# Graph attention with row and column tiles: rows weighed in odd steps, low parts shared out anew between VectorE and GpSimd

## The edit

The pool steps turn from even to odd, so GpSimd makes the low part of a column tile in odd steps and VectorE in even ones (one step later, between the two drains). The weighing of a row moves from the end of its seventh step to the middle of its eighth, and keeping its result one step on, to the start of the step. In the output stage the low parts of the first four tiles move from GpSimd to VectorE, the normalisation is cut in two halves with the high part a step later, and the first two aggregation groups come two steps later. Two stores of heads come one step later.

```diff
--- before.py
+++ after.py
@@ -8,7 +8,7 @@
 ROW_TILES = 8
 STREAMED_ROWS = (2, 5, 7)
 FIRST_COLS = 5
-TO_EXP, TO_HI, TO_LOW, TO_TURN_HI, TO_TURN_LO, TO_WEIGH, TO_KEEP = 1, 2, 3, 3, 4, 6, 7
+TO_EXP, TO_HI, TO_LOW, TO_TURN_HI, TO_TURN_LO, TO_WEIGH, TO_KEEP = 1, 2, 3, 3, 4, 7, 8
 OUT_STEP = 16
 OUT_ORDER = (8, 9, 10, 11, 0, 1, 2, 3, 12, 13, 14, 15, 4, 5, 6, 7)
 GROUPS = (2, 0, 3, 1)
@@ -131,7 +131,7 @@
     RESTORE_DIAG = {18: 2, 22: 3}
 
     def pool_step(s):
-        return s % 2 == 0
+        return s % 2 == 1
 
     def lo_count(n):
 
@@ -380,6 +380,7 @@
         row_kept = sem("row_kept")
         wo_split = sem("wo_split")
         o_hi_ready = sem("o_hi_ready")
+        o_lo_dve = sem("o_lo_dve")
         o_lo_pool = sem("o_lo_pool")
         ot_filled = sem("ot_filled")
         ot_act = sem("ot_act")
@@ -489,9 +490,9 @@
                         turn_high(r)
                     for n in loads_at(g):
                         load_mask(n)
-                    if s == 14 and h < H - 1:
+                    if s == 15 and h < H - 1:
                         store_head(h, 0)
-                    if s == 6 and h >= 1:
+                    if s == 7 and h >= 1:
                         store_head(h - 1, 1)
                     if s == 10 and h < H - 1:
                         store_head(h, CB0)
@@ -558,7 +559,7 @@
                 par, cols = h % 2, slice(i * HALF, (i + 1) * HALF)
                 pool.wait_ge(aux_done, job("proj", h, i) + 1)
                 if h >= 1:
-                    pool.wait_ge(lo_pool, lo_count(ST * (h - 1) + 2 + 2 * i))
+                    pool.wait_ge(lo_pool, lo_count(ST * (h - 1) + 1 + 2 * i))
                 if i == 0 and h > 1:
                     pool.wait_ge(scores_ready, (h - 1) * ST)
                 done = half_done(h, i)
@@ -590,14 +591,14 @@
                         g_.tensor_tensor(prob_lo(n), prob(s), prob_hi(n), ALU.subtract).then_inc(lo_pool, 1)
                     if h < H - 1 and s in (2, 4):
                         pack_second(h + 1, s // 2 - 1)
-                    for k in splits_at(s) if h == H - 1 else ():
+                    for k in splits_at(s) if h == H - 1 and s >= OUT_STEP + OUT_BUFS - OUT_AHEAD else ():
                         pool.wait_ge(o_hi_ready, k + 1)
                         g_.tensor_tensor(o_parts(k)[:, HK:2 * HK], kept(k), o_parts(k)[:, 0:HK],
                                          ALU.subtract).then_inc(o_lo_pool, 1)
 
             pool.wait_ge(late_loaded, 48)
             for n in range(NB):
-                pool.wait_ge(g_norm, n + 1)
+                pool.wait_ge(g_norm, 2 * n + 2)
                 b = GROUPS[n]
                 rows = x2[:, b * TB:(b + 1) * TB, :]
                 g_.tensor_tensor(rows, rows, bias.rearrange("p (o d) -> p o d", o=1).to_broadcast([P, TB, D]),
@@ -678,18 +679,24 @@
                 act.wait_ge(var_ready, 4 + n)
                 a.activation(root[:, cols], ve[:, cols], ACT.Sqrt).then_inc(root_ready, 1)
 
-            def normalise(n):
+            def normalise(n, half):
 
                 act.wait_ge(rstd_ready, 3 + n)
                 if n >= 2:
                     act.wait_ge(g_ready, n - 1)
-                for u in range(TB):
+                for u in range(half * TB // 2, (half + 1) * TB // 2):
                     k = GROUPS[n] * TB + u
                     last = a.activation(g_f(n)[:, u * D:(u + 1) * D], x2[:, k, :], ACT.Relu,
                                         bias=shift[:, k:k + 1], scale=rstd[:, k:k + 1])
                 last.then_inc(g_norm, 1)
-                act.wait_ge(g_norm, n + 1)
-                act.wait_ge(o_lo_pool, 2 * n + 2)
+
+            def high_g(n):
+
+                act.wait_ge(g_norm, 2 * n + 2)
+                if n < 2:
+                    act.wait_ge(o_lo_dve, 2 * n + 2)
+                else:
+                    act.wait_ge(o_lo_pool, 2 * n + 2 - OUT_BUFS)
                 a.activation(g_split[:, n * TB:(n + 1) * TB, 0, :],
                              g_f(n).rearrange("p (t d) -> p t d", d=D), ACT.Copy).then_inc(g_hi, 1)
 
@@ -722,10 +729,14 @@
                     if s == 22:
                         act.wait_ge(lo_dve, H * ST // 2)
                         act.wait_ge(lo_pool, H * ST // 2)
-                    if s in (22, 26, 30):
-                        normalise((s - 22) // 4)
+                    if s in (22, 23, 26, 27, 30, 31):
+                        normalise((s - 22) // 4, (s - 22) % 4)
+                    if s in (24, 28, 32):
+                        high_g((s - 24) // 4)
             block_roots(3)
-            normalise(3)
+            for half in range(2):
+                normalise(3, half)
+            high_g(3)
             for q in range(NB):
                 act.wait_ge(agg_done, q + 1)
                 a.activation(agg_sb(q), agg_ps(q).rearrange("p b c -> p (b c)"), ACT.Copy).then_inc(agg_ready, 1)
@@ -970,6 +981,10 @@
                 if k == 0:
                     dve.wait_ge(resident_stored, 16 * len(RESIDENT))
                 v.tensor_copy(o_parts(k)[:, 0:HK], kept(k)).then_inc(o_hi_ready, 1)
+                if k < OUT_BUFS:
+                    dve.wait_ge(o_hi_ready, k + 1)
+                    v.tensor_tensor(o_parts(k)[:, HK:2 * HK], kept(k), o_parts(k)[:, 0:HK],
+                                    ALU.subtract).then_inc(o_lo_dve, 1)
 
             def residual(k):
 
@@ -1049,8 +1064,8 @@
                     newton_rsqrt(dis[:, :], deg_root[:, :], deg[:, :], newton[:, :])
                 if s in (21, 25, 29):
                     scales((s - 21) // 4)
-                if s in (23, 27, 31):
-                    low_g((s - 23) // 4)
+                if s in (25, 29, 32):
+                    low_g((s - 24) // 4)
 
             def low(n):
 
@@ -1062,14 +1077,12 @@
                 for s in range(LAST_STEPS if last else ST):
                     n = ST * h + s
                     jobs = JOBS_AT[n] if s < ST else []
+                    for r in rows_at(n, TO_KEEP):
+                        keep_row(r)
                     for one in jobs[0:1]:
                         drain(*one)
-                    if 1 <= s <= ST and not pool_step(s - 1):
+                    if 1 <= n <= H * ST and not pool_step((n - 1) % ST):
                         low(n - 1)
-                    elif s == 0 and h >= 1:
-                        low(n - 1)
-                    for r in rows_at(n, TO_KEEP):
-                        keep_row(r)
                     for one in jobs[1:2]:
                         drain(*one)
                     if LAG <= s < ST + LAG and (s - LAG) % MP == MP - 1:
@@ -1283,7 +1296,10 @@
                 last.then_inc(w1_tr, 1)
 
             def transpose_heads(k):
-                pe.wait_ge(o_lo_pool, k + 1)
+                if k < OUT_BUFS:
+                    pe.wait_ge(o_lo_dve, k + 1)
+                else:
+                    pe.wait_ge(o_lo_pool, k - OUT_BUFS + 1)
                 if k == 0:
                     pe.wait_ge(aux_done, ROWS_DONE)
                 if k >= 2:
@@ -1328,7 +1344,7 @@
                 for k in range(group * TB, (group + 1) * TB):
                     aggregate(q, k)
 
-            IN_LOOP = {24: (0, 0), 25: (1, 0), 28: (0, 1), 29: (1, 1)}
+            IN_LOOP = {26: (0, 0), 27: (1, 0), 30: (0, 1), 31: (1, 1)}
 
             for h in range(H):
                 last_one = h == H - 1
@@ -1341,6 +1357,8 @@
                         fill(*one)
                     if s < ST:
                         scores(h, s, 1)
+                    for r in rows_at(n, TO_WEIGH):
+                        weigh_row(r)
                     if last_one and out_index(s) is not None:
                         transpose_heads(out_index(s))
                     for a in range(2):
@@ -1351,8 +1369,6 @@
                                 fill(*one)
                             if last_one and out_index(s - 1) is not None:
                                 project_out(out_index(s - 1))
-                    for r in rows_at(n, TO_WEIGH):
-                        weigh_row(r)
                     for one in jobs[2:]:
                         fill(*one)
                     if last_one and s == OUT_STEP - 1:
```

## What the kernel has to compute

```python
h = relu(layernorm(x))                       # x: 2048 x 256
q, k, v = h @ Wqs[i], h @ Wks[i], h @ Wvs[i] # 8 heads of 64
scores = q @ k.T / 8 + 0.01 * eye - 1e16 * (1 - max(adj, eye))
x = x + sum_over_heads(softmax(scores) @ v @ Wo[i])
h = relu(layernorm(x))
dis = (adj.sum(1) + 1e-8) ** -0.5
x = x + (dis[:, None] * adj * dis[None, :]) @ h @ W.T + b
```

## Baseline

| | us |
|---|---|
| median of 3 runs | 851.53 (848.87 to 855.42) |
| profiled execution, own time | 843.64 |
| span of the profile | 841.9 |
| TensorE (PE) busy | 733.7 (87%) |
| VectorE (DVE) busy | 650.2 (77%) |
| ScalarE (ACT) busy | 592.1 (70%) |
| GpSimd (POOL) busy | 505.7 (60%) |
| granted TensorE clock, mean | 0.98 |

### Profiler output for the unedited kernel

The page is one execution under the profiler, slowest core; times in us unless marked ns, Lnnn a source line. Parts: engine busy times, 40 slices in busy tenths (PEclk is TensorE's granted clock), DMA queues, the critical chain, the costliest instruction groups (busy, mean ns, idle before and its releaser), DMA issues.

```text
span 841.9 us, 22588 instructions
## 1 busy us (share of the span) xinstructions
PE 733.7 (87%) x9492; PEld 471.4 (56%) x9572; DVE 650.2 (77%) x1212; ACT 592.1 (70%) x558; POOL 505.7 (60%) x275
## 2 busy tenths in 40 slices
PE   2568799989998999899889988998899888679898
PEld 2334366546655665566556655665565565566455
DVE  7897887798779788978897789878977697565702
ACT  5877777768776887678768867886888888544310
POOL 1202876687658766876686678676866778733200
PEclk9879999999999999999999999999999999899999
DMA  9997889969996999699979978997999999973002
GB/s 279 388 423 285 187 175 187 194 155 183 188 207 136 181 212 199 130 203 202 173 163 188 207 147 172 205 196 151 186 217 208 198 250 213 188 137 71 1 26 76
DMA packets 332197, 157.59 MB, mean 187 GB/s; under 512 B 308288, under 2 KB 317376, under 8 KB 330048
## 3 DMA queue, kind: packets, MB, share of 16 engines
q1 hardware_dynamic: 332096, 156.14, 87.6%
HBM read 70.65 MB, written 14.16 MB: 101 GB/s over the span
## 4 chain that ended last, share of the span: by engine, by line
PE 40%; DVE 16%; POOL 13%; ACT 9%; DMA 9%; issue 8%; another core or an unknown queue 2%; SPq 1%; DVEq 0%; POOLq 0%; ACTq 0%
POOL work L553 7%; DMA work<-work 5%; DMA masks<-mask_rows 3%; PE aux_ps L1313 3%; PE aux_ps L1171 3%; DVE junk L869 3%; PE aux_ps L1160 3%; DVE work L1058 3%; PE aux_ps L1175 3%; POOL work L590 3%; PE scores_ps L1244 3%; DVE work L886 3%; PE aux_ps L1141 3%; PE scores_ps L1245 2%
## 5 line engine op out<-in xcount | busy, mean ns | idle before, releaser
L553 POOL TENSOR_TENSOR work<-work 128x1024 f16<-128x1024 f32 x128 | 273.4, 2156 | 13.8 <-DMA work<-work 12.3
L590 POOL TENSOR_TENSOR work<-work 128x1024 f16<-128x1024 f32 x64 | 146.2, 2284 | 159.8 <-ACT work L710 154.9
L706 ACT ACTIVATE work<-scores_ps 128x1024 f32<-128x1024 f32 x128 | 130.3, 1018 | 128.7 <-PE scores_ps L1246 93.4
L869 DVE CUSTOM_DVE_ANT_0 junk<-aux_ps,masks 128x1024 bf16<-128x1024 f32 x120 | 146.0, 1219 | 39.9 <-DMA masks<-mask_rows 20.0
L886 DVE CUSTOM_DVE_ANT_0 work<-aux_ps,masks 128x1024 f32<-128x1024 f32 x128 | 156.0, 1219 | 20.5 <-PE aux_ps L1175 10.3
L710 ACT ACTIVATE work<-work 128x1024 f16<-128x1024 f32 x128 | 135.5, 1059 | 12.1 <-PE acc_ps L1271 0.4
L1267 PE MATMUL acc_ps<-values,work 128*128 128x65 f16 x1024 | 120.6, 193 | 8.0 <-DVE work L1058 7.6
L634 ACT ACTIVATE work<-work,row_shift 128x2048 f32<-128x2048 f32 x64 | 127.3, 1989 | 0.0
L643 ACT ACTIVATE work<-work 128x2048 f16<-128x2048 f32 x64 | 121.4, 1896 | 0.0
L1271 PE MATMUL acc_ps<-values,work 128*128 128x65 f16 x1024 | 120.9, 196 | 0.0
L1267 PEld LDWEIGHTS acc_ps<-values,work 128*128 128x128 f16 x1024 | 97.7, 99 | 40.9 <-DVE work L1058 12.4
(11 more groups left out here) (168 smaller groups left out, 1435.1 us busy)
## 6 DMA issues: line engine op xcount, KB each, us to landing
masks<-mask_rows SPq DMA_DIRECT2D x83, 512.0 KB, 4.5
work<-in_adj_dram SPq DMA_DIRECT2D x16, 1024.0 KB, 9.5
mask_rows<-packs SPq DMA_DIRECT2D x9, 512.0 KB, 6.5
mask_rows<-masks SPq DMA_DIRECT2D x7, 512.0 KB, 6.0
heads_kept<-head_out SPq DMA_DIRECT2D x28, 128.0 KB, 4.4
work<-work SPq DMA_TRANSPOSE x192, 4.6
work<-in_x_dram SPq DMA_DIRECT2D x4, 512.0 KB, 5.5
packs<-in_x_dram SPq DMA_DIRECT2D x4, 512.0 KB, 4.4
```

Source lines behind the costliest of these rows:

```text
L553: g_.tensor_tensor(row_lo_sb[:, cols], row_prob(r)[:, cols], row_hi_sb(r)[:, cols], ALU.subtract).then_inc(row_lo, 1)
L590: g_.tensor_tensor(prob_lo(n), prob(s), prob_hi(n), ALU.subtract).then_inc(lo_pool, 1)
L706: a.activation(prob(s), scores_flat, ACT.Exp).then_inc(exp_done, 1)
L869: v.tensor_tensor_reduce(out=junk[:, n % 2, :], in0=aux_flat(n), in1=rows[:, half * HALF:(half + 1) * HALF], scale=1.0, scalar=-3e38, op0= ...
```

## Timing with the edit

Slower: a run takes 5.2% more time than it did.

The changed kernel takes 897.62 us (median of 4, 889.89 to 903.49) against 850.2 us before (846.17 to 855.42). The ratio is 1.0524, 95% interval 1.0425 to 1.0623: 5.2% slower, where a faster kernel was forecast. (The ratio leaves out the run of 903.49 us, which fell in a slow state.)

The account below looks back on a forecast made before the run. TensorE was taken as the bound in the loop over heads, with small VectorE waits; gains of about 18.5 us less a 7.5 us charge gave net 11 us off 851.5, so 840.5 us, range 826 to 857.

Parts of the forecast that it names:

- the change removes no work: Loop over heads: the work stays the same; weighing and VectorE's low part only move to the odd step; no size given.
- GpSimd's low part running straight into the row's pieces: Loop over heads: GpSimd's 2.13 us low part precedes the row's low parts; little gain, as the row was hardly ready sooner.
- 6.6 us of waits for row maxima: Loop over heads: the second maximum's fill comes later by one row's weighing, so this wait should nearly vanish.
- half of 16.1 us for column maxima: Row scores' first matmul: TensorE reaches the next row's fill later, with work in hand during VectorE's mask wait; 8 us won.
- The charge against the change: SyncE queue: high parts cannot be turned before an earlier row is weighed, mask loads stand behind; 7.5 us lost.
- the forecast's own way to the other side: Most heads: later weighing delays transposes and masks; 19.3 us mask wait passes to TensorE, grows two thirds; about 863 us.
- The output stage: Head of the output stage: TensorE waited 7.6 us for GpSimd's first low part; on VectorE it comes perhaps 4 us earlier.

## Review

### Why the prediction was wrong

The forecast was 840.5 us (826 to 857), a gain of 11 us; the kernel took 897.6 us against 850.2 us.

**The main cause: the turned parity puts VectorE's low parts and copies beside GpSimd's.** The change turned the steps in which the two engines make the low parts (the remainders of the fp16 split) of column tiles, odd for even; the weighing is TensorE's product of a row's turned probabilities with the values. With the weighing put back to its old place, so that only this parity (and the output stage) was changed, the kernel still took 896.6 us, 48 us more than the kernel before. With the parity and the output stage as before and only the weighing moved, it took 856.8 us, 8 us more. With the weighing put back and GpSimd's low parts cut to 8 of 1024 columns as well, it took 829.0 us, 6.1 us above the same cut of the kernel before (822.9 us). So about 42 of the 48 us hang on GpSimd working at full length beside VectorE. That GpSimd only delivered later does not explain them: with the weighing put back TensorE waited for no GpSimd instruction from 160 to 685 us, and the SyncE queue waited less for GpSimd's row pieces than in the kernel before (47.2 us against 85.0). TensorE's waits from 160 to 640 us, every one ended by VectorE, were 31.4 us before, 50.7 us with the weighing put back, and 15.4 us there with GpSimd cut short.

Before, GpSimd's 6.3 us of work (a column tile's low part of 2.13 us and a row's two pieces of 4.21 us, one after the other) began in the even step and was mostly over when VectorE came to its low part in the next even step: of the low parts between 150 and 680 us, 0.39 of their time had a GpSimd instruction beside it. In the changed kernel VectorE's low part stands in the odd step, in the midst of that work, and the share is 0.78 (both worked out from the two traces). A low part alone takes 1.22 us; its mean went from 1547 to 1763 ns, and that of one of the three copies of the packing from 792 to 1714 ns. Together that is 10.2 us and 10.4 us more between 160 us and the end of the seventh head, 3.5 us in each of some 5.9 heads, of the 6.0 us that a head grew. With the weighing put back the same groups were 36 us longer, about 6.2 us a head, of the 7.4 us that a head grew there.

**What failed in the prediction** is the step "the change removes no work": low parts and weighing were moved about as if each kept its length wherever it stood, so the lengthening of VectorE's instructions stood in the sum at nothing, without a reason. It was 20.6 us in 5.9 heads of the changed kernel and 36 us with the weighing put back. The rows showed GpSimd's low part running straight into the row's pieces, 6.3 us on end, and the only question put to them was whether the row came sooner. The other question, which VectorE instruction would now stand beside those 6.3 us, was not asked.

**The weighing was the second wrong step.** It was to win 6.6 us of waits for row maxima and half of 16.1 us for column maxima. Moved alone in the kernel before, it cost 8 us (ratio 1.0112, 1.0046 to 1.0179); in the changed kernel, on top of the turned parity, nothing that shows (897.6 us with it, 896.6 us without); but with GpSimd's low parts cut short in that kernel, 27.9 us (856.8 us with it, 829.0 without). The parts do not add: the turned parity is enough for the whole loss, and once GpSimd is out of the way, 34 us of the loss remain (856.8 us against 822.9), 27.9 of them by the later weighing. What the forecast missed there is a dependency: in the third step of each head TensorE begins a new column block and must have the row of the step before kept. The keeping had moved to the start of that third step, behind the evacuation and the packing of the next head. TensorE waited 23.7 us for it in six heads. With the keeping put ahead of evacuation and packing that wait fell to 2.8 us, but the kernel still took 884.7 us, a gain of 13 us by the medians and of some 7 us, not clear of noise, by the ratios to the kernel before. Whether this wait or that for later masks makes the 27.9 us stays open. The waits for row maxima did shrink, and those for column maxima rose from 16.1 to 27.2 us.

**The charge against the change was right in kind and too small.** It charged 7.5 us for rows that are turned later, because the SyncE queue has to wait until an earlier row is weighed. That queue's wait for weighed rows rose from 28.3 to 179.5 us, and the wait for masks behind it from 19.3 to 27.0 us. That was the forecast's own way to the other side (863 us), but it was not the main one: with the weighing put back VectorE waited only 11.9 us for masks (from 160 to 685 us) and the time was the same. (Two small slips: a quarter of 28.3 us is 7.1 us, not 7.5, and two thirds of 19.3 us on 851.5 us give 864 us.)

**The output stage** was to give 4 us. TensorE's wait for the first output low part fell from 7.6 to 4.5 us, but from the last evacuation to the end the kernel took 112.4 us against 112.3 us. No run changed the output stage alone.

**The clock added to the loss.** While TensorE stood still for a late kept row, the granted clock fell to half, and it stayed there for some us after. Stretches of 2 us in the changed kernel (window, length, TensorE busy, clock, DMA share, GB/s):

```profile
430.00:432.00 2.00, 0.00 (x0) 1.00 1.06 196
432.00:434.00 2.00, 0.00 (x0) 0.82 1.01 175
434.00:436.00 2.00, 1.53 (x15) 0.50 0.67 213
436.00:438.00 2.00, 2.00 (x17) 0.50 0.00 0
438.00:440.00 2.00, 2.00 (x7) 0.50 0.00 0
440.00:442.00 2.00, 2.00 (x53) 0.97 0.00 0
```

A wait of 4.96 us for the kept row ended at 434.47 us, and then some 6 us ran at 0.50, the lower level of 1.2 GHz. Summed over such stretches from 80 us to the last evacuation, about 10 us were at the lower level before and about 61 us now; 58 us with the weighing put back, 3 us there with GpSimd cut short. With the weighing put back TensorE waited for no kept row from 160 to 685 us; there the half clock comes with one wait of 3.0 us a head for column maxima. Half of the 51 us more, about 25 us, is the most that this can have cost. In the growth of a head, worked out from the traces (six heads), TensorE's idle time has 3.9 us (from 6.0 to 9.9) and its busy time, for the same matmuls, 2.2 us (from 76.0 to 78.2). So the clock is a part of the loss, but it goes with the waits: with the weighing put back and GpSimd cut short idle time fell to 2.8 us a head and busy time to 76.6. It is not a cause beside them. The Trainium skill, TensorE: Matmul & The Clock Gate, section "What's actually happening", says that the clock is gated by how busy TensorE has recently been; this trace agrees, with the clock falling near the end of the idle 5 us.

### What to carry to other kernels

When work is shared out between VectorE and GpSimd, look in the timelines at what stands beside what, not at the sum of each engine: a VectorE instruction of 1.22 us took up to 3.1 us beside GpSimd, and the profile books that as busy time, so it shows in the mean of a group and not in the waits. Here drains with one operand in PSUM kept their 1.22 us beside GpSimd's long subtractions, so they can stand there; subtractions and copies from SBUF belong in its gaps. And a part that costs little alone can hold the loss once another is gone (8 us alone, 27.9 us with GpSimd cut short), so take changes back one at a time and in both orders. And before a result is consumed one step later, follow who waits for it at the borders of blocks, where the order of the consumer is tightest.

### What the runs showed of the hardware that was not expected

The kernel before gained 27.7 us (822.9 us against 850.6) when GpSimd's low parts were cut to 8 columns, with VectorE's low parts down from 1547 to 1221 ns. GpSimd, busy 60% of the span and waiting most of the rest, was thus worth 3% of the time without ever being the engine that TensorE waited for in the loop (none of its waits from 160 to 640 us). In the cut kernel TensorE's waits, all for VectorE, were 14.8 us in that stretch, for 31.4 before. A part of the gain may also lie in the row pieces that reach the transposes earlier (the SyncE queue waited 6.9 us for them, from 150 to 700 us, for 87.0 before); the two were not told apart.
